# Recurrent layer on one core: the guess moves take the middle state's norm from its parts

## The diff under test

In the guess moves the middle state is no longer formed. With the product y, the entry u and the norm r of the state before, the squared norm is taken as |y|^2 + r (2 w.(u G) + r |u|^2) over C, where w is the state ahead of the product and the projection of u by the left matrix is a fourth projected tile. ScalarE squares y out of PSUM and takes the root, with the square as its bias and r as its scale; VectorE forms the inner product, the entry's norm and their sum. Each pair has four projected tiles instead of three, a third of the width more to copy, and the setup has one more weight product and its copy. The second pass keeps its middle state.

```diff
@@ setup: one more weight product, copied to MNT[:, 2, :]
+            pe.wait_ge(S["mt_copied"], 1)
+            pe.matmul(GRAM[0][:, 0:P], M[:, :], OL[:, :], start=True, stop=True).then_inc(S["g_done"], 1)
...
+            act.wait_ge(S["g_done"], 1)
+            act.copy(MNT[:, 2, :], GRAM[0][:, 0:P]).then_inc(S["nt_copied"], 1)
@@ TensorE, pair(i)
-                pe.wait_ge(S["nt_copied"], 1)
+                pe.wait_ge(S["nt_copied"], 2)
                 b = PJ[i % 2]
-                pe.matmul(b[:, 0:2 * P], XNT[:, tile(2 * q)], MNT[:, :, :].rearrange("p a c -> p (a c)"),
+                pe.matmul(b[:, 0:3 * P], XNT[:, tile(2 * q)], MNT[:, :, :].rearrange("p a c -> p (a c)"),
                           start=True, stop=True)
-                pe.matmul(b[:, 2 * P:3 * P], XNT[:, tile(2 * q + 1)], MNT[:, 0, :], start=True,
+                pe.matmul(b[:, 3 * P:4 * P], XNT[:, tile(2 * q + 1)], MNT[:, 0, :], start=True,
                           stop=True).then_inc(S["uz_done"], 1)
@@ ScalarE, pair_copied(i)
-                act.copy(UZ[:, uz(2 * q):uz(2 * q) + 3, 0:P],
-                         PJ[i % 2][:, 0:3 * P].rearrange("p (a c) -> p a c", a=3)).then_inc(S["uz_copied"], 1)
+                act.copy(UZ[:, uz(2 * q):uz(2 * q) + 4, 0:P],
+                         PJ[i % 2][:, :].rearrange("p (a c) -> p a c", a=4)).then_inc(S["uz_copied"], 1)
@@ ScalarE, a guess move
-                    act.wait_ge(ssm_ready, m + 1)
...
+                    act.wait_ge(y1_done, m + 1)
+                    act.activation(SQY[:, :], YB[:, 0:P], ACT.Square, scale=1.0 / math.sqrt(C),
+                                   accum_out=SSY[:, 0:1]).then_inc(ssy_ready, 1)
+                    act.wait_ge(ssy_ready, m + 1)
+                    act.wait_ge(cross_ready, m + 1)
+                    act.activation(RT[:, j:j + 1], CROSS[:, 0:1], ACT.Sqrt, bias=SSY[:, 0:1],
+                                   scale=norm_of(m)).then_inc(rm_ready, 1)
@@ VectorE
-            def mid_norm(m):
-                dve.wait_ge(mid_ready, m + 1)
-                dve.tensor_tensor_reduce(out=SQM[:, 0:E], in0=WMID[:, 0:E], in1=WMID[:, 0:E], scale=1.0,
-                                         scalar=0.0, op0=ALU.mult, op1=ALU.add,
-                                         accum_out=SSM[:, 0:1]).then_inc(ssm_ready, 1)
+            def inner(m, j):
...
+                dve.tensor_tensor_reduce(out=SQM[:, 0:P], in0=W[:, 0:P] if m else ROWS,
+                                         in1=UZ[:, uz(j) + 2, 0:P], scale=2.0 / C, scalar=0.0, op0=ALU.mult,
+                                         op1=ALU.add, accum_out=INNER[:, 0:1]).then_inc(inner_ready, 1)
+
+            def entry_norm(m, j):
...
+                dve.tensor_tensor_reduce(out=SQU[:, 0:E], in0=UZ[:, uz(j), 0:E], in1=UZ[:, uz(j), 0:E],
+                                         scale=1.0 / C, scalar=0.0, op0=ALU.mult, op1=ALU.add,
+                                         accum_out=SSU[:, j // 2:j // 2 + 1]).then_inc(ssu_ready, 1)
+
+            def cross(m, j):
...
+                dve.scalar_tensor_tensor(out=CROSS[:, :], in0=SSU[:, j // 2:j // 2 + 1], scalar=norm_of(m),
+                                         in1=INNER[:, :], op0=ALU.mult, op1=ALU.add).then_inc(cross_ready, 1)
@@ VectorE, the guess moves (INNER_LATE = (0, 10))
+                if m in INNER_LATE:
+                    inner(m, j)
+                entry_norm(m, j)
+                cross(m, j)
                 rows_prepared(m)
                 if ends_pass(m + 1):
                     end_prepared(m)
-                mid(m, j)
-                mid_norm(m)
                 second(m, j)
                 end(m, j)
+                if m + 1 < GUESSES and m + 1 not in INNER_LATE:
+                    inner(m + 1, j + 2)
                 transposed(m + 1)
```

More of the change, by code:

```diff
@@ L78, in uz @@
     def uz(j):
-        return (j // 2) * 3 + (2 if j % 2 else 0)
+        return (j // 2) * 4 + (3 if j % 2 else 0)
     def turn_of(j):
@@ L91, in bass_layer @@
     V_COPIED = {1: (0,), 3: (1,), 5: (2,), 7: (3,), 9: (4,), 11: (5,), 13: (6, 7)}
+    INNER_LATE = (0, 10)
     SD_AT = {2: 6, 5: 7}
@@ L110, in bass_layer @@
         VT = sb("VT", [P, STEPS * P])
-        UZ = sb("UZ", [P, STEPS // 2 * 3, PITCH])
+        UZ = sb("UZ", [P, STEPS // 2 * 4, PITCH])
         W = sb("W", [P, PITCH])
@@ L123, in bass_layer @@
         SSM = sb("SSM", [P, 1])
+        SSY = sb("SSY", [P, 1])
+        SSU = sb("SSU", [P, STEPS // 2])
+        INNER = sb("INNER", [P, 1])
+        CROSS = sb("CROSS", [P, 1])
+        SQY = sb("SQY", [P, P])
+        SQU = sb("SQU", [P, PITCH])
         RT = sb("RT", [P, STEPS])
@@ L148, in bass_layer @@
         WCT = sb("WCT", [P, P])
-        MNT = sb("MNT", [P, 2, P])
+        MNT = sb("MNT", [P, 3, P])
         MNTD = sb("MNTD", [P, P])
@@ L184, in bass_layer @@
             stats_done mv_done sd_done rstd_done xn_done xt_done xt_copied
-            mt_done mt_copied m_done m_copied o2_done o2_copied nt_done nt_copied ntd_copied
+            mt_done mt_copied m_done m_copied o2_done o2_copied nt_done nt_copied ntd_copied g_done
             hop_done hop_copied rows_done uz_done uz_copied v_done v_copied
@@ L200, in bass_layer @@
         y1_done, y2_done, pre_ready = sem("y1_done"), sem("y2_done"), sem("pre_ready")
+        ssy_ready, ssu_ready = sem("ssy_ready"), sem("ssu_ready")
+        inner_ready, cross_ready = sem("inner_ready"), sem("cross_ready")
         mid_ready, ssm_ready, rm_ready = sem("mid_ready"), sem("ssm_ready"), sem("rm_ready")
@@ L211, in bass_layer @@
         VB = [*([bank[4]] * 7), bank[3]]
+        ROWS = HB[0][:, 0:P]
         TM, SHIFT_OUT = bank[3][:, 0:P], bank[5][:, P:P + 1]
@@ L472, in _ @@
                 if m < GUESSES:
-                    act.wait_ge(ssm_ready, m + 1)
+                    act.wait_ge(y1_done, m + 1)
[5 more added lines that the diff above has]
+                                   scale=norm_of(m)).then_inc(rm_ready, 1)
                 else:
-                    act.wait_ge(mid_ready, m + 1)
+                    act.wait_ge(mid_ready, m - GUESSES + 1)
                     act.activation(SQM[:, 0:E], WMID[:, 0:E], ACT.Square, accum_out=SSM[:, 0:1]).then_inc(ssm_ready, 1)
-                    act.wait_ge(ssm_ready, m + 1)
-                act.activation(RT[:, j:j + 1], SSM[:, 0:1], ACT.Sqrt, scale=1.0 / C).then_inc(rm_ready, 1)
+                    act.wait_ge(ssm_ready, m - GUESSES + 1)
+                    act.activation(RT[:, j:j + 1], SSM[:, 0:1], ACT.Sqrt, scale=1.0 / C).then_inc(rm_ready, 1)
                 if m - 2 in FFN_A:
@@ L684, in mid @@
                                          in1=YB[:, 0:E], op0=ALU.mult, op1=ALU.add).then_inc(mid_ready, 1)
-            def mid_norm(m):
-                dve.wait_ge(mid_ready, m + 1)
-                dve.tensor_tensor_reduce(out=SQM[:, 0:E], in0=WMID[:, 0:E], in1=WMID[:, 0:E], scale=1.0,
-                                         scalar=0.0, op0=ALU.mult, op1=ALU.add,
-                                         accum_out=SSM[:, 0:1]).then_inc(ssm_ready, 1)
+            def inner(m, j):
+                dve.wait_ge(S["uz_copied"], min(m, len(PAIRS) - 1) + 1)
+                if m == 0:
+                    dve.wait_ge(ss_ready, 1)
+                else:
+                    dve.wait_ge(w_ready, m)
+                dve.tensor_tensor_reduce(out=SQM[:, 0:P], in0=W[:, 0:P] if m else ROWS,
+                                         in1=UZ[:, uz(j) + 2, 0:P], scale=2.0 / C, scalar=0.0, op0=ALU.mult,
+                                         op1=ALU.add, accum_out=INNER[:, 0:1]).then_inc(inner_ready, 1)
+            def entry_norm(m, j):
+                dve.wait_ge(S["eps_ready"], 3)
+                dve.wait_ge(S["uz_copied"], min(m, len(PAIRS) - 1) + 1)
+                dve.tensor_tensor_reduce(out=SQU[:, 0:E], in0=UZ[:, uz(j), 0:E], in1=UZ[:, uz(j), 0:E],
+                                         scale=1.0 / C, scalar=0.0, op0=ALU.mult, op1=ALU.add,
+                                         accum_out=SSU[:, j // 2:j // 2 + 1]).then_inc(ssu_ready, 1)
+            def cross(m, j):
+                dve.wait_ge(inner_ready, m + 1)
+                dve.wait_ge(ssu_ready, m + 1)
+                dve.wait_ge(r_ready, m + 1)
+                dve.scalar_tensor_tensor(out=CROSS[:, :], in0=SSU[:, j // 2:j // 2 + 1], scalar=norm_of(m),
+                                         in1=INNER[:, :], op0=ALU.mult, op1=ALU.add).then_inc(cross_ready, 1)
             def second(m, j):
@@ L978, in _ @@
                         pe.wait_ge(S["v_copied"], BATCHES)
-                    pe.wait_ge(mid_ready, m + 1)
+                    pe.wait_ge(mid_ready, m - GUESSES + 1)
                     pe.transpose(TM, WMID[:, 0:P], IDENT[:, :]).then_inc(tm_done, 1)
```

## The computation

```python
def rms(z): return z / jnp.sqrt(jnp.mean(z * z, axis=-1, keepdims=True) + EPS)
def polar_orthogonal(W, iters=12):
    X = W / (jnp.linalg.norm(W) + 1e-08)
    ...                                    # 12 times: X = 1.5 X - 0.5 X X^T X
q = x @ Wq.T ; v = x @ Wv.T
def step(h, q_t):                          # scanned over the 512 rows of a sequence
    h_new = rms(h @ O_lh.T + q_t @ O_rh.T)
    return (h_new, h_new)
Y = (qs * v) @ Wc.T                        # attention
ffn = sqrt((xn @ cos(theta + theta_noise))**2 + (xn @ sin(phi + phi_noise))**2)
```

## Baseline

| what | measured |
|---|---|
| median of three runs | 133.3 us |
| the profiled execution, its own time | 133.81 us |
| its span | 131.9 us |
| PE busy | 111.8 us (85%) |
| DVE (VectorE) busy | 84.3 us (64%) |
| ACT (ScalarE) busy | 76.3 us (58%) |
| POOL busy | 67.9 us (51%) |
| chain that ended last | PE 65%, DVE 19%, ACT 6%, issue 5% |
| ACT root of the middle norm, L478, mean of 30 | 203 ns |

### Its profile

The page is one execution under the profiler, slowest core; times in us unless marked ns, Lnnn a source line. Parts: engine busy times, 40 slices in busy tenths (PEclk is TensorE's granted clock), DMA queues, the critical chain, the costliest instruction groups (busy, mean ns, idle before and its releaser), DMA issues.

```text
span 131.9 us, 2448 instructions
## 1 busy us (share of the span) xinstructions
PE 111.8 (85%) x643; PEld 84.7 (64%) x643; DVE 84.3 (64%) x357; ACT 76.3 (58%) x284; POOL 67.9 (51%) x112
## 2 busy tenths in 40 slices
PE   6989999979988777789898969999999999986510
PEld 6867777768966454657676647676776676765300
DVE  3347766765476566455666647888788778878710
ACT  4155566594645556566665666766776776655100
POOL 6354899882450350532422125588888678865200
PEclk9999999999999999999999999999999999999985
DMA  3982000000000000000000000021020202202110
GB/s 112 287 319 98 2 5 2 0 0 0 0 5 0 0 0 2 0 0 0 0 5 0 0 0 2 2 82 76 4 84 0 79 0 82 79 5 79 40 47 10
DMA packets 3346, 4.98 MB, mean 38 GB/s; under 512 B 448, under 2 KB 1344, under 8 KB 3328
## 3 DMA queue, kind: packets, MB, share of 16 engines
q1 hardware_dynamic: 3024, 4.46, 9.6%
q0 software_dynamic: 160, 0.26, 0.6%
q10 hardware_dynamic: 144, 0.07, 0.2%
HBM read 2.69 MB, written 2.10 MB: 36 GB/s over the span
## 4 chain that ended last, share of the span: by engine, by line
PE 65%; DVE 19%; ACT 6%; issue 5%; DVEq 1%; ACTq 0%
PE bank L944 10%; PE bank L962 9%; PE bank L927 9%; PE bank L907 6%; PE bank L858 5%; DVE W L700 4%; DVE WMID L683 3%; DVE SQM L688 3%; PE bank L963 3%; PE bank L842 3%; PE bank L935 3%; PE bank L980 3%; DVE bank L694 2%; PE bank L843 2%; PE bank L800 2%
## 5 line engine op out<-in xcount | busy, mean ns | idle before, releaser
L301 POOL TENSOR_SCALAR XN<-X,MV,RSTD 128x128 f32<-128x128 f32 x32 | 25.1, 796 | 21.6 <-DVE RSTD L577 21.6
L927 PE MATMUL bank<-CS,XNT 128*128 128x256 f32 x64 | 16.5, 380 | 0.0
L308 POOL TENSOR_TENSOR FS<-FSQ 128x256 f32<-128x256 f32 x16 | 11.7, 729 | 8.1 <-ACT FSQ L458 8.1
L944 PE MATMUL bank<-WCT,PV 128*128 128x128 f32 x64 | 14.8, 312 | 0.5 <-DVE OUT L718 0.4
L440 ACT ACTIVATE SQE<-W 128x129 f32<-128x129 f32 x30 | 9.4, 313 | 9.7 <-DVE W L700 9.7
L907 PE MATMUL bank<-IDENT,W 128*128 128x128 f32 x29 | 9.5, 327 | 6.5 <-DVE W L700 6.1
L313 POOL TENSOR_TENSOR XF<-X,FR 128x256 f32<-128x256 f32 x16 | 11.7, 731 | 6.4 <-ACT FR L465 6.4
L962 PE MATMUL bank<-PXT,WT 128*128 128x128 f32 x58 | 14.0, 323 | 1.2 <-DVE WT L667 1.2
L683 DVE SCALAR_TENSOR_TENSOR WMID<-UZ,RT,bank 128x129 f32<-128x129 f32 x29 | 10.2, 350 | 6.8 <-PE bank L962 6.4
L907 PEld LDWEIGHTS bank<-IDENT,W 128*128 128x128 f32 x29 | 4.0, 138 | 14.7 <-DVE W L700 14.7
L667 DVE COPY WT<-bank 128x128 f32<-128x128 f32 x28 | 8.2, 291 | 8.2 <-PE bank L907 8.2
(11 more groups left out here) (167 smaller groups left out, 260.9 us busy)
## 6 DMA issues: line engine op xcount, KB each, us to landing
X<-in_L_attn_x_dram SPq DMA_DIRECT2D x8, 256.0 KB, 5.3
out_dram<-OUT SPq DMA_DIRECT2D x7, 256.0 KB, 2.0
out_dram<-OUT SPq DMA_DIRECT2D x2, 128.0 KB, 1.8
WP<-in_L_attn_W_rh_dram ACTq DMA_DIRECT2D x1, 64.0 KB, 2.0
WP<-in_L_attn_W_lh_dram SPq DMA_DIRECT2D x1, 64.0 KB, 2.2
ANG<-in_L_ffn_theta_dram POOLq DMA_DIRECT2D x1, 64.0 KB, 3.3
WV<-in_L_attn_Wv_dram SPq DMA_DIRECT2D x1, 64.0 KB, 3.1
ANG<-in_L_ffn_phi_dram POOLq DMA_DIRECT2D x1, 64.0 KB, 3.1
```

What stands on the lines that cost most here:

```text
L301: pool.tensor_scalar(XN[:, t, :], X[:, t, :], MV[:, t, 0:1], RSTD[:, t:t + 1], ALU.subtract, ALU.mult).then_inc(S["xn_done"], 1)
L308: pool.tensor_tensor(FS[:, f % 2, :, :], FSQ[:, f % 2, :, 0:P], FSQ[:, f % 2, :, P:2 * P], ALU.add).then_inc(S["ffn_sum"], 1)
L927: last = pe.matmul(FB[:, i * 2 * P:(i + 1) * 2 * P], XNT[:, tile(2 * f + i)], CS[:, :], start=True, stop=True)
L944: pe.matmul(OUT_BANKS[j % 3], PV[:, j % 4, :], WCT[:, :], start=True, stop=True).then_inc(S["y_done"], 1)
```

## Forecast, written ahead of the run

The prediction took one loop through TensorE and VectorE to pace the guess moves and TensorE's waits the setup; 0.9 + 0.65 lost minus 1.7 gained, about -0.15 us, gave 133.1 us, range 132.2 to 134.2 us.

## On the chip

About level: a run takes 0.33% less time than it did.

After the change the kernel takes 132.82 us, the median of 12 runs (132.35 to 133.44), beside 133.24 us before in the same comparison (12 runs, 132.86 to 133.55): ratio 0.9967, 95% interval 0.9951 to 0.9982, so 0.42 us faster.

A forecast was written before the change was run, and what follows sets the result against it.

The forecast's parts named there:

- nine moves without pairs or with late stalls: Guess moves other than 0, 2, 4, 10 and 12: end update starts sooner, about 1.7 us gained over nine moves.
- the five other moves: Moves 0, 2, 4, 10 and 12: become TensorE-bound through the fourth tile, lose 0.16 to 0.3 us each, together 0.9 us.
- the setup ahead of the first move: TensorE ahead of the moves: extra weight product and two wider pairs add 3 times 0.22 us, 0.65 us.
- square and root: ScalarE in the guess moves: replace L683 and L688, about 0.55 us, up to 0.63 us with the root's own 0.2 us.
- moves 6 and 9: Two guess moves counted to gain 0.3 to 0.4 us, against 0.1 to 0.2 us for most moves without pairs.
- ScalarE was not free: Guess moves: UZ copies hold ScalarE past the product; a third wider, they last about 0.2 us longer, reducing the 0.4 us gain.
- TensorE to be last there: Moves with two pairs: a fourth tile adds 0.43 us on TensorE, where the transpose's weight load had waited only 0.27 us.
- the prediction's grouping: Guess moves and setup: nine moves gain 1.7 us, moves 0, 2, 4, 10 and 12 lose 0.9, setup loses 0.65.
- the seven for which 0.1 to 0.2 us each had been counted: Gaining guess moves other than 6 and 9: the end update comes 0.1 to 0.2 us sooner in each.

## Afterwards

### Why the prediction was right in sum, and which of its terms were not

The prediction said 133.1 us, hardly a difference, from three terms: 1.7 us gained in nine moves without pairs or with late stalls, 0.9 us lost in the five other moves, 0.65 us lost in the setup ahead of the first move. Measured: 0.42 us faster, 132.82 us. **The main cause of the 0.42 us is a guess pass 0.88 us shorter (37.10 us for 37.98, from the end update of move 0 to that of move 13; a move's length is the distance between two end updates) against a setup 0.46 us longer, and the whole net gain of that pass comes from three moves that had waited for something else.** Moves 3, 6 and 9 gave 1.39 us, move 10 took 0.49, the nine others 0.02 in all.

- **Three stalls, not a shorter chain.** Moves 3 and 6 were 3.47 and 3.41 us long because VectorE stood behind a row deviation that ScalarE had put after its copies, and did a reciprocal, statistics, middle state, norm and `second` one after another behind it. Without the middle state less work stands behind that wait: move 3 took 3.05 us, and in move 6, 2.96 us, the deviation is no longer what comes last, but ScalarE's square and root behind it. Moving the deviation ahead of the copies in the kernel before took both moves to 2.77 us, 1.37 us off the guess pass; in the kernel after the same edit took 0.13. So the change and that edit remove the same stall, and their gains do not add up. Move 9 was 3.30 us because the middle norm took 0.82 us for 0.30 beside a two-input sum on GpSimd; with that sum moved, and nothing else, the move took 2.77 us. The prediction had given moves 6 and 9 0.3 to 0.4 us each and move 3 no more than an ordinary move; they gave 0.45, 0.52 and 0.42.
- **Ordinary moves: the size of the root was wrong.** The prediction counted square and root at 0.55 to 0.63 us, with the root at 0.2 us, from an instruction of the same function and size. The new root takes two tensors, one as bias and one as scale, and lasted 387 ns, so that square and root took 0.79 us. With a root of the same size without them (203 ns; that kernel leaves two parts of the norm out) the kernel took 130.8 us, 2.0 us less than after, and twelve of thirteen moves fell by 0.08 to 0.19 us. The Trainium skill, ScalarE: Activation LUTs, section What ACT_TABLE_LOAD costs, says that each per-partition pointer operand of an ACTIVATE adds about 93 ns; the traces agree, with 203, 295 and 387 ns for none, one and two.
- **Ordinary moves: ScalarE was not free.** This step held. In move 12 the first product starts at 70.31 us and the square at 71.07, behind two 512-wide copies; in move 11, where the copies end about when the product does, the square follows the product's start by 0.53 us. From product to end update, move 12 took 1.70 us before and 1.66 after: the 0.65 us of VectorE work that left was replaced by 0.2 us of waiting for ScalarE and 0.8 us of square and root.
- **Moves with two pairs.** The prediction took TensorE to be last there and counted 0.16 to 0.3 us each. TensorE did become full, and with the fourth tile alone, the middle state kept, the next end update came 0.09 to 0.22 us later behind five of the seven moves with pairs. But together with the new norm the cost has another place. With three tiles in place of four (a kernel that leaves out the tile that the norm needs) it took 131.24 us, and six moves, each behind two pairs, were 0.20 to 0.22 us shorter. That is as much as the two copies of ScalarE had grown, 1.06 us for 0.84, and in the trace of move 1 the chain that ended last runs from the state's norm over these copies, the square and the root to the end update. Five of the six fell as well when only the root was shortened. So ScalarE, not TensorE, was last there. The new norm alone had made four of these moves shorter than before, 2.56 to 2.58 us for 2.77 or 2.78, and the wider tile took that back. Move 10, whose inner product waits for a fresh copy and whose square stands behind three copies, lost 0.49 us.
- **Setup.** Three times 0.22 us were predicted, 0.46 us measured. The two wider pairs cost their 0.22 us each; the extra weight product fell into a wait: the first pair began at 31.79 us for 31.75, and in both kernels its weight load had waited 0.20 us for ScalarE's copy of XNT.
- **The sum was nearer than its terms, and that was luck.** By end updates, in the prediction's grouping, 1.33 us were gained for 1.7, 0.45 lost for 0.9 and 0.43 for 0.65 with move 0 counted there: each term came out smaller, and the errors of gain and loss partly cancelled. The gain came from other moves as well: six of the seven for which 0.1 to 0.2 us each had been counted lost 0.06 us together.

Once the stalls are gone the change does not pay in this form. With the deviation and the GpSimd sum reordered, and the middle state formed as before, the kernel took 131.50 us (ratio 0.9873, 0.9840 to 0.9906). The changed kernel with the deviation reordered, whose move 9 has no such meeting left (2.78 us), took 132.55 us (ratio 0.9943, 0.9922 to 0.9963). A changed kernel without the fourth tile that still forms the right norm was run in one form only, with the product written a second time for the inner product, and took 133.07 us (ratio 0.9982, 0.9957 to 1.0008). Whether a better one would pay is open.

### What to carry to other kernels

Where a few turns of a loop are longer than the rest, find what they wait for first: here an instruction's place in ScalarE's queue and one in GpSimd's were worth 1.9 us of the guess pass together, and a change that was meant to shorten the whole chain gained, net, only through those same waits. Work that is taken off one engine's chain and put on another's must be priced in the form it will have there, with its operands, and behind the queue that stands in front of it. Work that comes sooner can also meet a neighbour that it used to miss.

### What the runs showed of the hardware

- A VectorE instruction with two tensors in SBUF that ran beside a two-input sum or addition of GpSimd ended only behind it: the middle norm took 0.82 us for 0.30, the entry's norm 0.81 for 0.28 and the inner product 0.66 for 0.29, each ending about 0.15 us behind GpSimd, and the 128x1 `cross` 0.79 for 0.22, ending 0.02 us behind. The Trainium skill, SBUF — State Buffer, section Who interferes with whom, says that such an instruction contends with a GpSimd instruction that reads SBUF; the rows above agree. `second` and `end`, which have one tensor in SBUF and one in PSUM, kept their 0.35 us beside GpSimd.
- With the one sum of GpSimd reordered, the granted clock of TensorE fell in the profiled execution, in a stretch that was not edited: TensorE was busy for 0.64 and 0.32 us of the two microseconds from 76 to 78 at a clock of 1.00, and from 79 to 82 us the clock was 0.50 (1.2 GHz). In the kernel before, TensorE was busy for 0.64 and 0.34 us of the same two, and the clock stayed at 1.00. So the same short lull brought the clock down in one execution and not in the other; why was not settled.
